# Queries and self attention amid the context units at the opening of a two-way attention stage

## What was changed

In the opening, TensorE turns the queries of group zero right after the first unit of group one, takes the self scores right after the second half of the keys is turned, and takes the first values after the third unit; the list of slots, ScalarE, VectorE and GpSimd follow. ScalarE's copy of group one's own weights moves ahead of the keys; GpSimd's subtraction for these weights waits until the second half of the keys is scaled. The statistics of group one's inputs are read from the bank itself for four heads, ahead of the sums, and the copy of that bank waits for them. The scaling of the cross outputs becomes a function of its own; in the last group it stands ahead of that group's sums. Waits on slots and helper functions that are not shown stay as they are.

```diff
--- before.py
+++ after.py
@@ -806,14 +806,16 @@
             order.append((use, turn[-1]))
 
         small = lambda *use: order.append((use, 4))
-        for use in (("X", 0, 0), ("X", 0, 1), ("HT",), ("X", 0, 2), ("P", 0), ("XT", 0, 0), ("X", 1, 0), ("XT", 0, 1), ("X", 1, 1), ("QK", 0), ("X", 1, 2)):
+        for use in (("X", 0, 0), ("X", 0, 1), ("HT",), ("X", 0, 2), ("P", 0), ("XT", 0, 0), ("X", 1, 0), ("QK", 0), ("XT", 0, 1), ("X", 1, 1), ("X", 1, 2)):
             big(*use)
-        small("X", 0, 3), small("V", 0), small("X", 1, 3)
+        small("X", 0, 3), small("SS", 0), small("V", 0), small("X", 1, 3)
         for g in range(GROUPS):
             f, more, project = g + 1, g + 1 < GROUPS, 0 < g < GROUPS - 1
             if g == 1:
                 big("T", g - 1, 2), small("T", g - 1, 3)
-            big("C", g, 0, 0), small("SS", g)
+            big("C", g, 0, 0)
+            if g:
+                small("SS", g)
 
             big("C", g, 0, 1, skip=int(g > 1)), big("C", g, 1, 0), big("C", g, 1, 1)
             if more:
@@ -905,6 +907,8 @@
                 pool.tensor_tensor(qk_rstd[:], qk_mv[:, :, 1], neg_half[:, 0:6], ALU.pow).then_inc(s["qk_rms"], 1)
 
             def qk_centred(f):
+                if f == 1:
+                    pool.wait_ge(s["qk_copied"], f)
                 rows = qk_raw[:, f % 2]
                 pool.tensor_tensor(rows, rows, qk_mv[:, :, 0].unsqueeze(2).broadcast_to([P, 6, P]), ALU.subtract).then_inc(s["qk_centred"], 1)
 
@@ -929,6 +933,13 @@
                 t0, t1 = ((0, HALF_TILES), (HALF_TILES, CT))[i]
                 pool.wait_ge(s["x_eps"], 2 * f + i + 1)
                 pool.tensor_tensor(rx[:, t0:t1], ssq[:, t0:t1], neg_half[:, 0:t1 - t0], ALU.pow).then_inc(s["x_rms"], 1)
+
+            def self_normed(g):
+                pool.wait_ge(s["rsum_self"], g + 1)
+                pool.tensor_tensor(carrier[:], sms[:, 0:1], sms[:, 0:1], ALU.mult)
+                for n in range(HPG):
+                    last = pool.tensor_scalar(probs_s[:, n], probs_s[:, n], sms[:, n:n + 1], 1.0, ALU.mult, ALU.mult)
+                last.then_inc(s["norm_self"], 1)
 
             def output_weights_low(g):
                 pool.wait_ge(s["wp_hi_done"], g + 1)
@@ -956,18 +967,15 @@
             qk_roots(0)
             x_roots(0, 1)
             first_value_weights()
+            pool.wait_ge(s["x_normed"], 2)
+            low_group(pool, wb, 1, "own")
+            self_normed(0)
             x_roots(1, 0)
-            low_group(pool, wb, 1, "own")
+            x_roots(1, 1)
             for g in range(GROUPS):
                 f, more, project = g + 1, g + 1 < GROUPS, 0 < g < GROUPS - 1
-                pool.wait_ge(s["rsum_self"], g + 1)
-                pool.tensor_tensor(carrier[:], sms[:, 0:1], sms[:, 0:1], ALU.mult)
-                for n in range(HPG):
-                    last = pool.tensor_scalar(probs_s[:, n], probs_s[:, n], sms[:, n:n + 1], 1.0, ALU.mult, ALU.mult)
-                last.then_inc(s["norm_self"], 1)
-                if g == 0:
-                    x_roots(1, 1)
                 if g:
+                    self_normed(g)
                     output_weights_low(g - 1)
                 if f + 1 < GROUPS:
                     scale_group(pool, wb, f + 1)
@@ -1033,6 +1041,8 @@
             def inputs_copied(f):
                 sl.wait_full(act, "P", f)
                 ps = at("P", f)
+                if f == 1:
+                    act.wait_ge(s["qk_stat"], 3)
                 pair_of = ps[:, 1].rearrange("p (t j d) -> p j t d", t=TT, j=2)
                 last = act.activation(qk_raw[:, f % 2, 0:4].rearrange("p h d -> p (h d)"), ps[:, 0], ACT.Copy)
                 if f % 2:
@@ -1122,14 +1132,16 @@
             x_drained(0, 2)
             x_drained(0, 3)
             high_group(act, wb, 1, "ctx")
+            sl.wait_full(act, "P", 0)
+            high_group(act, wb, 1, "own")
             x_turned(0, 0)
             x_drained(1, 0)
+            qk_turned(0)
             x_turned(0, 1)
+            self_exp(0)
             x_drained(1, 1)
-            qk_turned(0)
+            x_drained(1, 2)
             first_values_copied()
-            high_group(act, wb, 1, "own")
-            x_drained(1, 2)
             x_drained(1, 3)
 
             for g in range(GROUPS):
@@ -1143,7 +1155,8 @@
                     ternary_rounded(g - FF_FIRST_ROUND)
                 elif g == FF_FIRST_ROUND + FF_WEIGHTS:
                     ternary_clipped(FF_WEIGHTS - 1)
-                self_exp(g)
+                if g:
+                    self_exp(g)
                 cross_exp(g, 0)
                 sl.wait_full(act, "SP", g)
                 sl.release(act.activation(flat(sT), at("SP", g)[:, 0], ACT.Copy), "SP", g)
@@ -1244,9 +1257,14 @@
                 sl.release(dve.tensor_copy(qk_raw[:, 1, 4:6], at("P", 0)[:, 1].rearrange("p (t j d) -> p j t d", t=TT, j=2)[:, 1]), "P", 0)
 
             def inputs_stats(f):
-                dve.wait_ge(s["qk_copied"], f)
+                if f == 1:
+                    sl.wait_full(dve, "P", f)
+                    rows = [at("P", f)[:, 0, n * P:(n + 1) * P] for n in range(4)] + [qk_raw[:, 1, n] for n in range(4, 6)]
+                else:
+                    dve.wait_ge(s["qk_copied"], f)
+                    rows = [qk_raw[:, f % 2, n] for n in range(6)]
                 for n in range(6):
-                    last = dve.bn_stats(qk_stats[:, n], qk_raw[:, f % 2, n])
+                    last = dve.bn_stats(qk_stats[:, n], rows[n])
                 last.then_inc(s["qk_stat"], 1)
                 dve.wait_ge(s["qk_stat"], 2 * f + 1)
                 for n in range(6):
@@ -1292,7 +1310,7 @@
                 sl.wait_out(dve, "OS", g)
                 round_fp8_halfway(dve, ys[:], es[:], s["rounded_s"], 5 * g)
 
-            def cross_quantised(g):
+            def cross_scaled(g):
                 sl.wait_full(dve, "OX", g)
                 dve.wait_ge(s["rows_copied"], g + 1)
                 for h in range(HPG):
@@ -1300,6 +1318,8 @@
                     last = dve.scalar_tensor_tensor(out=yx[:, cols], in0=at("OX", g)[:, 0, cols], scalar=inv_smooth[:, g, 2 + h:3 + h], in1=rsum_rows[:, cols],
                                                     op0=ALU.mult, op1=ALU.mult)
                 sl.release(last, "OX", g)
+
+            def cross_quantised(g):
                 sl.wait_out(dve, "OX", g)
                 round_fp8_halfway(dve, yx[:], ex[:], s["rounded_x"], 5 * g)
                 round_fp8_finish(dve, yx[:], ex[:], wide_x[:], cat_x[:], s["rounded_x"], 5 * g)
@@ -1361,37 +1381,45 @@
             first_inputs_normed(first_heads)
             x_split(0, 0)
             x_normed(0, 1)
+            x_stats(1, 0)
+            self_max(0)
+            x_split(0, 1)
+            qk_split(0)
+            self_sum(0)
             round_fp8_halfway(dve, y_all[:, 1], e_all[:, 1], s["rounded_v"], 0)
             round_fp8_finish(dve, y_all[:, 1], e_all[:, 1], wide_all[:, 1], xq_all[:, 1], s["rounded_v"], 0)
-            x_stats(1, 0)
-            x_split(0, 1)
             x_stats(1, 1)
-            qk_split(0)
             own_tokens(1, x_res, picked, x_own[:, 0])
             x_stats(1, 2)
+            x_normed(1, 0)
             x_stats(1, 3)
             for g in range(GROUPS):
                 f, more, project = g + 1, g + 1 < GROUPS, 0 < g < GROUPS - 1
-                self_max(g)
+                if g:
+                    self_max(g)
                 row_max(g, 0, 0)
                 row_max(g, 0, 1)
                 row_max_joined(g, 0)
-                self_sum(g)
+                if g:
+                    self_sum(g)
                 row_max(g, 1, 0)
                 if g == 0:
-                    x_normed(1, 0)
                     x_normed(1, 1)
                 row_max(g, 1, 1)
                 row_max_joined(g, 1)
+                if g:
+                    cross_scaled(g - 1)
                 if not more:
                     row_sums(g)
                 if g:
                     cross_quantised(g - 1)
+                if g == 0:
+                    inputs_stats(f)
                 if more:
                     row_sums(g)
                 if project:
                     self_halfway(g)
-                if more:
+                if more and g:
                     inputs_stats(f)
                 if more and not project:
                     x_split(f, 0)
@@ -1422,6 +1450,7 @@
                 elif more:
                     qk_split(f)
             output_added(GROUPS - 2)
+            cross_scaled(GROUPS - 1)
             cross_quantised(GROUPS - 1)
             output_added(GROUPS - 1)
 
@@ -1584,11 +1613,12 @@
             inputs(0)
             x_turned(0, 0)
             x_projected(1, 0)
+            qk_turned(0)
             x_turned(0, 1)
+            self_scores(0)
             x_projected(1, 1)
-            qk_turned(0)
+            x_projected(1, 2)
             first_values()
-            x_projected(1, 2)
```

(2 more changed lines are left out.)

## The program it belongs to

```python
ln_out = _ln(hidden_states, ln_w, ln_b)
q = _ln(_fp8_linear_pertensor(ln_out, wq, wq_scale, q_in_scale).reshape(b, s, g, hpg, d), qln_w, qln_b)
k = _ln(_fp8_linear_pertensor(ln_out, wk, wk_scale, k_in_scale).reshape(b, s, g, d), kln_w, kln_b)
v = _fp8_linear_pertensor(ln_out, wv, wv_scale, v_in_scale).reshape(b, s, g, d)
core = _gqa(q, k, v).reshape(b, s, nh * d)                      # self attention, 256 keys
qx = _ln(_fp8_linear_pertensor(ln_out, wqx, wqx_scale, qx_in_scale).reshape(b, s, g, hpg, d), qxln_w, qxln_b)
kx, vx = jnp.split(jnp.einsum('bsi,oi->bso', cond, w_kv_x), 2, axis=-1)
kx = _ln(kx.reshape(b, sc, g, d), kxln_w, kxln_b)
xout = _gqa(qx, kx, vx.reshape(b, sc, g, d)).reshape(b, s, nh * d)   # cross attention, 1601 keys
cat = jnp.concatenate([core, xout], axis=-1)
return jnp.einsum('bsi,oi->bso', _div_clamp_fp8(cat, proj_smooth), wproj) * (proj_in_scale * proj_w_scale)
```

## Baseline

| | us |
|---|---|
| median of 3 runs | 418.28 (417.37 to 418.99) |
| the profiled execution | 417.26 |
| its span, on the slowest core | 415.5 |
| TensorE matmul busy in the span | 373.3 (90%) |
| VectorE, ScalarE, GpSimd busy | 268.4, 250.4, 226.7 |
| TensorE busy from 130 to 140 us | 5.99 of 10 |
| TensorE busy from 140 to 150 us | 7.34 of 10 |
| TensorE busy from 150 to 170 us | 17.00 of 20 |
| TensorE busy from 170 to 190 us | 16.75 of 20 |
| TensorE busy in each 20 us from 190 to 370 us | 20.00 of 20 |
| TensorE busy from 370 to 390 us | 16.12 of 20 |

### One profiled run, no edit

One profiled execution on the slowest core, in us unless ns is written; L12 is line 12 of the kernel. 1 busy time (PEld: TensorE's weight loads), 2 busy tenths in 40 slices (PEclk: granted clock), 3 DMA queues, 4 the chain that ended last, 5 costly groups with the idle time before them and its releaser, 6 DMA issues. The chain is left out here.

```text
span 415.5 us, 6902 instructions; the slowest of 8 cores (409.9 to 415.5 us)
## 1 busy us (share of the span) xinstructions
PE 373.3 (90%) x2594; PEld 346.5 (83%) x2594; DVE 268.4 (65%) x587; ACT 250.4 (60%) x449; POOL 226.7 (55%) x213
## 2 busy tenths in 40 slices
PE   1998899999778777789999999999999999997894
PEld 1988788998678676689999999999989999987773
DVE  2175767778567877667657757668568466563554
ACT  3436355363315536677687787696897887676132
POOL 2444839677425425677756656567577575552130
PEclk9999999999899889998999999999999999999998
DMA  7740470701004022002402403301041201001000
GB/s 201 247 162 0 129 275 8 254 1 52 0 2 168 2 101 91 11 2 84 170 1 81 174 0 116 139 2 53 21 183 50 98 31 53 2 5 47 0 2 13
DMA packets 7520, 31.47 MB, mean 76 GB/s; under 512 B 2112, under 2 KB 2368, under 8 KB 5184
## 3 DMA queue, kind: packets, MB, share of 16 engines
q1 hardware_dynamic: 7488, 31.04, 21.6%
HBM read 30.90 MB, written 0.13 MB: 75 GB/s over the span
## 5 line engine op out<-in xcount | busy, mean ns | idle before, releaser
L139 PE MATMUL b_slot<-wb_hi,ctx_features_hi 128*128 128x256 f32 (+1 forms) x208 | 62.8, 302 | 1.0 <-PEq L162 1.0
L140 PE MATMUL b_slot<-wb_lo,ctx_features_hi 128*128 128x256 f32 (+1 forms) x208 | 59.5, 286 | 0.0
L141 PE MATMUL b_slot<-wb_hi,ctx_features_lo 128*128 128x256 f32 (+1 forms) x208 | 59.2, 284 | 0.0
L1562 PE MATMUL b_slot<-pT,vx 128*128 128x256 f32 (+1 forms) x208 | 50.1, 379 | 0.0
L744 POOL TENSOR_TENSOR wb_lo<-wb_raw,wb_hi 128x512 fp32r<-128x512 f32 (+1 forms) x16 | 39.3, 2462 | 16.5 <-ACT wb_hi L738 8.0
L931 POOL TENSOR_TENSOR rx<-ssq,neg_half 128x8 f32<-128x8 f32 (+1 forms) x16 | 23.5, 1471 | 36.3 <-DVE ssq L1200 36.3
L1562 PEld LDWEIGHTS b_slot<-pT,vx 128*128 128x128 f32 (+1 forms) x208 | 38.1, 190 | 3.8
L1274 DVE TENSOR_REDUCE mxp<-b_slot 128x1 f32<-128x800 f32 (+1 forms) x32 | 31.0, 986 | 15.6 <-PE b_slot L141 15.5
L139 PEld LDWEIGHTS b_slot<-wb_hi,ctx_features_hi 128*128 128x128 f32 (+1 forms) x208 | 39.5, 190 | 1.5 <-issue 1.2
L1074 ACT ACTIVATE probs_cross<-b_slot,mxx 128x800 f32<-128x800 f32 (+1 forms) x32 | 29.4, 925 | 18.1 <-DVE mxx L1278 17.7
L140 PEld LDWEIGHTS b_slot<-wb_lo,ctx_features_hi 128*128 128x128 f32 (+1 forms) x208 | 39.3, 189 | 0.6
(11 more groups left out here) (319 smaller groups left out, 1147.9 us busy)
## 6 DMA issues: line engine op xcount, KB each, us to landing
wb_raw<-dram_w_group SPq DMA_DIRECT2D x8, 1024.0 KB, 9.1
vg_raw<-dram_abc_vg SPq DMA_DIRECT2D x4, 1024.0 KB, 7.4
wp_raw<-dram_w_proj SPq DMA_DIRECT2D x8, 512.0 KB, 4.3
sqk_raw<-dram_abc_sqk SPq DMA_DIRECT2D x3, 768.0 KB, 6.0
wo_raw<-dram_abc_wo SPq DMA_DIRECT2D x4, 512.0 KB, 4.9
ff_raw<-dram_w_gate SPq DMA_DIRECT2D x2, 1024.0 KB, 6.9
ff_raw<-dram_w_up SPq DMA_DIRECT2D x2, 1024.0 KB, 7.1
ff_raw<-dram_w_down SPq DMA_DIRECT2D x2, 1024.0 KB, 6.7
```

What stands on the lines that cost most here:

```text
L139: pe.matmul(out, lh, rh, start=first, stop=False, **kw)
L140: pe.matmul(out, lh, rl, start=False, stop=False, **kw)
L141: return pe.matmul(out, ll, rh, start=False, stop=last, **kw)
L1562: last = pe.matmul(at("OX", g)[:, 0, 0:2 * P], vx[g % 2][0:r, t], pT[m % 2][0:r, i], start=t == 0, stop=t == CT - 1)
```

## Timing with the edit

The kernel now needs 1.7% less time.

The kernel after takes 411.47 us (median of 4 runs, 410.44 to 412.37), the kernel before 418.55 us beside it. The ratio is 0.9834 with a 95% interval of 0.9803 to 0.9866, so 7.1 us are gained, with 5.6 to 8.2 us inside the interval. Times, medians and ratios in this document leave out the runs in which the cores of a die were slow throughout at a lower clock.

The account below looks back on a forecast made before the run. TensorE was taken to bound the kernel. Gains of 0.8 + 1.5 + 1.5 + 0.7 and about 1.5, less 1.8, made 4.2 us; with 0.6 us at the end, 4.8 us: 418.3 becomes 413.5 us, range 411.0 to 416.3.

Parts of the forecast that it names:

- The opening is bound by TensorE's waits, and those listed there come down: Ahead of about 190 us TensorE idles for late inputs; the change acts mostly there, and its waits shrink.
- smaller waits and a fuller TensorE: A gain of about 1.5 us, added to the listed waits of 0.8, 1.5, 1.5 and 0.7 us.
- The 2.7 us wait for the scaled keys stays, but takes in 0.8 us of query transposes: Opening: the second half's scaled keys hang on VectorE and stay late; query transposes fit into the wait, gaining 0.8 us.
- The 1.5 us ahead of the self scores and the 1.5 us for the self probabilities go: Earlier weight copy and self scores some 10 us earlier remove both TensorE waits, gaining 1.5 us each.
- Statistics read straight from the bank take away most of the 0.7 us wait for the queries of group one: Input statistics read from PSUM start the chain behind the 0.7 us wait sooner; most of that wait goes.
- The wait of 1.5 us for the low half of the next keys shrinks little: TensorE's 1.5 us wait for the low half of the next keys was claimed to shrink little.
- New waits: 1.1 us for the first values' copy, 0.7 us for ScalarE ahead of the first cross sums: Last context unit waits about 1.1 us for copied values, first cross sums some 0.7 us for ScalarE; 1.8 us lost.
- Scaling group six ahead of the last sums takes 0.6 us out of a 1.2 us wait: At the end, scaling group six ahead of the sums takes about 0.6 us out of a 1.2 us wait.
- The way to the other side: GpSimd's long subtraction holds up VectorE's query split and rounding; opening loses 8 us, kernel 421 us; slower had chance 0.04.
- The price of 1.4 us for each small operation: Each of six small VectorE operations beside GpSimd's subtraction held about 1.4 us, from one that took 1.55 us.

## Looking back

### Why the gain was larger than the waits that the prediction counted

The main cause is that TensorE, which bounds this kernel, idles less in the opening of the stage: its waits from the end of group one's first context unit to 190 us fell from 9.0 to 4.8 us, as the mean of 8 cores. The second cause is its clock: the longest of those waits, 2.7 us for the scaled keys, brought a stretch at the lower granted clock (0.50) on six of eight cores, and with that wait broken up on none. Filling that wait with multiplications that nothing reads, and changing nothing else, made the kernel before 2.3 us faster (416.5 us beside 418.8 us, ratio 0.9937) and its opening 1.8 us shorter, with that stretch on no core. Putting such a wait back into the kernel after cost 2.5 us (413.93 us), 1.0 us of it in waits, and seven of eight cores had the stretch again.

The prediction was 413.5 us, a gain of 4.8 us; measured were 411.47 us and 7.1 us. Point by point:

- **The opening is bound by TensorE's waits, and those listed there come down.** Right. The sum of waits fell by 4.2 us, 3.5 us of it in the opening; the prediction had 4.2 us. But 1.5 us of that was named only as smaller waits and a fuller TensorE, from no row. What the runs showed in its place is 1.2 us at the low half of the next keys and 0.9 us at a bank of the cross exponentials, less 0.5 us more for the row sums. That these make 1.6 us is luck.
- **The 2.7 us wait for the scaled keys stays, but takes in 0.8 us of query transposes.** Right: what TensorE waits there, now in two parts, fell from 2.7 to 1.9 us as the mean of 8 cores. The step that failed is the one beside it: this wait was priced at its length alone, and the sum had no term for the clock. Broken into shorter waits it also brought back clock, 1.3 us as the mean of the cores in the opening (clock lost, that is the sum of one minus the granted clock over time, 3.0 us before, 1.7 us after), and the opening became 1.8 us shorter when the wait was filled by itself.
- **The 1.5 us ahead of the self scores and the 1.5 us for the self probabilities go.** Right: both went. With self attention alone put back, the waits rose by 1.3 us and the time by 1.4 us, to 412.84 us; the wait ahead of the self scores came back at 0.7 us only, with the weight copy still early.
- **Statistics read straight from the bank take away most of the 0.7 us wait for the queries of group one.** Right: the wait is gone, and the middle of the stage, from the first cross values to the last self scores, in which it lay, is 0.8 us shorter. With the statistics put back it came back at 0.7 us.
- **The wait of 1.5 us for the low half of the next keys shrinks little.** Wrong: it fell to 0.3 us. The early statistics are the reason, since they no longer stand between the sums and the key split on VectorE; with them put back the wait was 1.5 us again, and the time 412.33 us.
- **New waits: 1.1 us for the first values' copy, 0.7 us for ScalarE ahead of the first cross sums.** The first came out at 1.1 us. The row sums do wait 0.7 us (0.2 us before), but for VectorE; for ScalarE TensorE waits 0.8 us ahead of a unit of cross scores, in place of 0.9 us ahead of group one's key transposes.
- **Scaling group six ahead of the last sums takes 0.6 us out of a 1.2 us wait.** Right in kind, 0.4 us in size: the wait fell to 0.8 us and the sums came 0.45 us earlier (11.3 to 10.85 us after the last self scores). With this part alone in the kernel before the trace shows 0.4 us, and the timed 417.91 us is not clear of noise.
- **The way to the other side, VectorE held up by GpSimd's long subtraction.** It did not come: the subtraction takes 3.49 us beside VectorE, but VectorE waits for TensorE for 2.15 us of it, and the query cast behind it takes 0.28 us. The price of 1.4 us for each small operation was not sound either: the one operation it was read from ended with the subtraction beside it (162.30 and 162.27 us), so on this row one operation was held once, to the subtraction's end.

The three parts that were undone one by one in the kernel after raise TensorE's waits up to 190 us by 1.3 us (self attention), 1.3 us (statistics) and 1.0 us (the query transposes out of the wait), 3.6 us of the 4.2 us. The early weight copy was not tried by itself. What a single execution loses to the clock still varies: in the kernel after two cores lost none in the opening, four lost 1.7 us and two lost 3.4 us, and since the time is that of the slowest core, this moves the measured time by about as much as the smaller parts of the change. Of the measured 7.1 us, 5.85 us are accounted for by stretches (5.2 opening, 0.8 middle, 0.45 to the sums of group seven, less 0.6 for a lower clock on more cores behind them), and the interval of 5.6 to 8.2 us leaves the rest open. So 1.3 us of clock is the part of the surplus of 2.3 us over the prediction that the traces show; the rest is not told from noise.

The traces tell of the clock thus: the granted clock sinks behind TensorE's waits, in the core read in detail to single multiplications of 0.41 us in place of 0.28 us, behind a wait of 2.76 us. On one core of the kernel with the wait put back, the whole window from 150 to 155 us was granted 0.50 of full speed, 1.2 GHz of 2.4. The Trainium skill, in "TensorE: Matmul & The Clock Gate", section "What's actually happening", says that a gate passes half of the pulses of an idle engine's clock, 1.2 GHz in place of 2.4 GHz, and is set by how busy the engine has been lately. The runs agree: with the wait filled by multiplications that nothing reads, the fall behind it did not come on any of the eight cores, and the mean clock lost in the opening fell from 3.0 to 1.1 us.

### What to carry to other kernels

Where TensorE bounds, price a wait in its stream by its length and also by the clock of the work behind it: a wait of 2.7 us cost another 1.8 us in this opening. Work that is ready, such as transposes of another chain, is best put into the longest wait, since breaking it up can give back more than the work's own length: taking 0.8 us of query transposes and the self scores behind them out of that wait again cost 2.5 us. When statistics and splits of several chains share one engine, write down which of them stands directly ahead of the operand that TensorE needs next; moving a 2 us block of statistics one place forward took 1.2 us out of a wait that seemed to belong to another chain.

### What the runs showed of the hardware

The clock lost in the opening is close to 0, 1.7 or 3.4 us, and once 5.1 us, on every core of every trace read here, and cores of one execution differ in it although they run the same instructions: the opening of the kernel after took 40.7 us on one core and 43.2 us on another.

In the three traces in which the wait for the scaled keys stands in one piece and unfilled (the kernel before, the same with the early scaling in the last group, and the kernel after with the wait put back), the 19 cores on which it was 2.66 us or longer had a stretch at the lower clock behind or within it, and the five on which it was 1.7 to 2.45 us had none there. This is no bound for other kernels: earlier in the opening the clock also fell on 41 of the 64 cores of the eight traces, behind two waits of mostly 1.3 us each with 1.2 us of work between them.

In the profiled execution of the kernel before, the four cores of one die also ran at a granted clock of 0.81 from about 189 to 199 us while TensorE was busy throughout, a 256-column multiplication starting every 0.133 us in place of 0.118 us. It cost these cores 1.4 us in the middle of the stage and was in no other trace of this study. The Trainium skill, in "TensorE: Matmul & The Clock Gate", section "Seeing it yourself", tells of a limiter that takes a whole die to 13/16 of the clock, 0.81; the trace agrees in the figure and in that all four cores of the die show it. The section also says that the limiter holds while the load lasts; here the clock was back at full from about 199 us on, though TensorE was busy in each 20 us up to 370 us.

A filler multiplication of the float32 identity by itself is recorded as two instructions (16 for 8) and takes 0.24 us (5.18 us for 22).
